# Two FP4 quantisers with their values in PSUM and their rounding constants made by ScalarE

**Profile.** The page is one execution under the profiler, slowest core; times in us unless marked ns, Lnnn a source line. Parts: engine busy times, 40 slices in busy tenths (PEclk is TensorE's granted clock), DMA queues, the critical chain, the costliest instruction groups (busy, mean ns, idle before and its releaser), DMA issues.

```text
span 278.4 us, 5533 instructions; the slowest of 8 cores (275.0 to 278.4 us)
## 1 busy us (share of the span) xinstructions
PE 232.7 (84%) x2103; PEld 161.9 (58%) x2103; DVE 218.5 (78%) x490; ACT 139.6 (50%) x268; POOL 107.9 (39%) x107
## 2 busy tenths in 40 slices
PE   1879979989896887528859969999987999899993
PEld 0433433333343573215638757878676989789992
DVE  6887767899987699989989797778886676567554
ACT  2437756788874646523545546454532252442320
POOL 5714171000011002588988888787775000100000
PEclk9999968999998999957997999999999999999998
DMA  5999900000000000000000000000000000000000
GB/s 108 246 200 186 308 28 1 4 1 3 3 1 0 4 1 0 0 0 1 2 0 2 0 4 2 0 2 2 0 2 2 2 5 0 0 2 19 0 0 21
DMA packets 9961, 8.10 MB, mean 29 GB/s; under 512 B 3600, under 2 KB 8784, under 8 KB 9936
## 3 DMA queue, kind: packets, MB, share of 16 engines
q1 hardware_dynamic: 9504, 7.74, 11.5%
q10 hardware_dynamic: 432, 0.02, 0.1%
HBM read 7.46 MB, written 0.26 MB: 28 GB/s over the span
## 4 chain that ended last, share of the span: by engine, by line
PE 50%; DVE 26%; issue 7%; POOL 7%; ACT 6%; DMA 2%; SPq 1%; ACTq 0%; DVEq 0%
PE bank L1052 44%; DVE left L956 3%; DVE left L939 3%; DVE fsum L932 2%; DVE fmin L925 2%; POOL left L537 2%; POOL left L528 2%; POOL left L530 2%; DVE right L759 2%; ACT right L625 2%; PE bank L1297 2%; DVE xn L795 1%; DMA left<-in_L_attn_W_o_u 1%; DVE fmax L926 1%; DVE right L747 1%
## 5 line engine op out<-in xcount | busy, mean ns | idle before, releaser
L1052 PE MATMUL bank<-right 128*32 128x256 f32 (+3 forms) x496 | 53.9, 371 | 6.8 <-DMA right<-NMT 2.2
L831 DVE TENSOR_REDUCE NM<-bank 128x1 f32<-128x512 f32 x64 | 40.7, 683 | 9.4 <-PE bank L1052 9.3
L1052 PEld LDWEIGHTS bank<-right 128*32 128x32 f32 (+2 forms) x496 | 20.3, 105 | 36.6 <-issue 11.8
L625 ACT ACTIVATE right<-bank 128x512 f32<-128x512 f32 x64 | 34.6, 595 | 10.3 <-PE bank L1052 10.2
L537 POOL TENSOR_TENSOR left<-left,frec 128x1024 f32<-128x1024 f32 x16 | 30.6, 1910 | 4.8 <-DVE frec L933 4.7
L669 ACT ACTIVATE left<-left 128x1024 f32<-128x1024 f32 x16 | 16.9, 1057 | 29.8 <-POOL left L530 29.8
L1052 PE MATMUL bank<-right,w 128*128 128x256 f32 x128 | 30.6, 382 | 0.3 <-DVE right L1018 0.3
L1052 PE MATMUL bank<-left,right 128*32 128x128 f32 x672 | 21.7, 275 | 5.4 <-DVE left L939 5.3
L710 ACT ACTIVATE right<-bank 128x256 f32<-128x256 f32 x32 | 12.2, 384 | 26.5 <-PE bank L1052 21.7
L1018 DVE TENSOR_TENSOR right<-right,bank 128x256 f32<-128x256 f32 x32 | 13.3, 420 | 15.3 <-ACT right L710 15.1
L1052 PEld LDWEIGHTS bank<-left,right 128*32 128x32 f32 x672 | 17.4, 110 | 13.4 <-DVE left L939 10.4
(11 more groups left out here) (209 smaller groups left out, 433.4 us busy)
## 6 DMA issues: line engine op xcount, KB each, us to landing
w<-in_L_ffn_W SPq DMA_DIRECT2D x2, 1024.0 KB, 11.9
left<-in_L_attn_Wq SPq DMA_DIRECT2D x1, 512.0 KB, 6.1
left<-in_L_attn_Wk SPq DMA_DIRECT2D x1, 512.0 KB, 7.0
wv<-in_L_attn_Wv SPq DMA_DIRECT2D x1, 512.0 KB, 5.2
wo<-in_L_attn_Wo SPq DMA_DIRECT2D x8, 64.0 KB, 4.8
right<-NMT SPq DMA_DIRECT2D x32, 1.0 KB
left<-in_L_wmod SPq DMA_DIRECT2D x1, 384.0 KB, 7.6
xin<-in_L_attn_x SPq DMA_DIRECT2D x1, 256.0 KB, 4.1
```

Source lines behind the costliest of these rows:

```text
L625: nc.scalar.activation(PT[:, 2 * (q % 2):2 * (q % 2) + 2, x, :], bank[3 + p % 3][:, :].rearrange("p (c t) -> p c t", c=2), ACT.Exp, scale= ...
L831: nc.vector.tensor_reduce(NM[:, i, h:h + 1], bank[u % 3][:, :], AX.X, ALU.max, negate=True).then_inc(S["s1_red"], 1)
L1052: return nc.tensor.matmul(o, l, r, start=start, stop=stop)
```

**Old kernel.**

| what | us |
|---|---|
| time, median of 3 runs | 278.28 (277.95 to 279.29) |
| time of the profiled execution | 280.46 |
| its span, slowest core (cores 275.0 to 278.4) | 278.4 |
| PE busy | 232.7 (84%) |
| DVE (VectorE) busy | 218.5 (78%) |
| ACT (ScalarE) busy | 139.6 (50%) |
| POOL (GpSimd) busy | 107.9 (39%) |

**Computes.**

```python
def fp4_quant_dequant(x):                  # blocks of 16 along the last dim
    xb = x.reshape(shape[:-1] + (shape[-1] // 16, 16))
    scale = jnp.maximum(jnp.max(jnp.abs(xb), axis=-1, keepdims=True) / 6.0, 1e-12)
    xn = xb / scale
    idx = jnp.searchsorted(_MID, jnp.abs(xn))   # grid 0 .5 1 1.5 2 3 4 6
    return (_GRID[idx] * jnp.sign(xn) * scale).reshape(shape)

h = silu(fp4_linear(x, w_gate)) * fp4_linear(x, w_up)     # 512 x 352
x = x + gb * fp4_linear(h, w_down)                        # h is quantised here
...
# linear attention that follows: q, k features
f = einsum(K, t); feats = maximum(concat([softmax(f), softmax(-f)]), 1e-12)
kv = cumsum(kf * v); o = (qf . kv) / (qf . cumsum(kf) + 1e-12)
```

**Patch.** The quantisers of tiles 2 and 3 use a new function. The values are kept in bank 3 or 4, as are the block maxima and reciprocals; the exponent part e stays in SBUF. ScalarE computes e' = relu(M*e - M), with M = 1.5 * 2^22, which replaces the maximum with 1; two VectorE steps then add and take away e' + M. The scale is written a second time to SBUF for the last step, which writes SBUF. The steps of the two tiles are laid out anew between the items, and the first `attend`, which writes bank 3, waits for all four quantisers.

```diff
-QUANT_STEPS = 9
+QUANT_STEPS, PSUM_STEPS = 9, 8
+MAGIC = 1.5 * 2.0 ** 22
...
-LATER = {0: ([], ["turn_h"] + ["quant_h"] * 2, ["down"]),
-         1: ([], ["quant_h"] * 3, ["down_add", "norm_a"] + ["quant_h"] * 2),
-         2: ([], ["scale_a", "turn_a", "ones1"], ["quant_h"] * 3 + ["turn_h"]),
-         3: ([], [], ["quant_h"] * 2 + ["down"]),
-         4: ([], [], ["quant_h"]),
-         5: ([], ["down_add", "norm_a"], ["quant_h"]),
+LATER = {0: ([], ["turn_h", "quant_h", "round_up"], ["quant_h", "down"]),
+         1: ([], ["quant_h"] * 2, ["down_add", "norm_a"] + ["quant_h"] * 2),
+         2: ([], ["scale_a", "turn_a", "ones1"], ["quant_h"] * 2 + ["turn_h"]),
+         3: ([], ["quant_h", "round_up"], ["quant_h", "down"]),
+         4: ([], ["quant_h"], ["quant_h"]),
+         5: ([], ["down_add", "norm_a"], []),
...
+        ROUND_BANKS = {2: bank[3], 3: bank[4]}
...
+                step(nc.gpsimd.memset(less_magic[:, :], -MAGIC))
...
+            def round_up(q):
+                act.wait_ge(S["qe_ready"], q + 1)
+                e = quant_h_scratch[0]
+                nc.scalar.activation(e, e, ACT.Relu, scale=MAGIC, bias=less_magic[:, :]).then_inc(S["qr_ready"], 1)
...
+            def quantize_psum(i):
+                b = ROUND_BANKS[i]
+                src, v, dst, e = (t.rearrange("p (b k) -> p b k", k=BLK) for t in (hh[:, i], b[:, 0:I0], hq2[:, i], quant_h_scratch[0]))
+                nb = I0 // BLK
+                amax_b, scale_b, inv_b = (b[:, o:o + nb] for o in (384, 416, 448))
+                kept = scale[:, 0:nb]
+                wide = lambda t: t.unsqueeze(2).broadcast_to([P, nb, BLK])
+                m = mark(nc.vector.tensor_reduce(amax_b, src, AX.X, ALU.max, apply_absolute_value=True))
+                yield
+                dve.wait_ge(S["dve_step"], m)
+                nc.vector.tensor_scalar(kept, amax_b, 1.0 / 6.0, EPS_Q, ALU.mult, ALU.max)
+                m = mark(nc.vector.tensor_scalar(scale_b, amax_b, 1.0 / 6.0, EPS_Q, ALU.mult, ALU.max))
+                yield
+                dve.wait_ge(S["dve_step"], m)
+                m = mark(nc.vector.reciprocal(inv_b, scale_b))
+                yield
+                dve.wait_ge(S["dve_step"], m)
+                m = mark(nc.vector.scalar_tensor_tensor(v, src, 1.0 - 2.0 ** -22, wide(inv_b), ALU.mult, ALU.mult))
+                yield
+                dve.wait_ge(S["dve_step"], m)
+                nc.vector.tensor_scalar(e.bitcast(I32), v.bitcast(I32), 0x7F800000, None, ALU.bitwise_and).then_inc(S["qe_ready"], 1)
+                yield
+                dve.wait_ge(S["qr_ready"], i - 1)
+                m = mark(nc.vector.scalar_tensor_tensor(v, e, MAGIC, v, ALU.add, ALU.add))
+                yield
+                dve.wait_ge(S["dve_step"], m)
+                m = mark(nc.vector.scalar_tensor_tensor(v, v, -MAGIC, e, ALU.add, ALU.subtract))
+                yield
+                dve.wait_ge(S["dve_step"], m)
+                nc.vector.tensor_tensor(dst, v, wide(kept), ALU.mult).then_inc(S["hq2_ready"], 1)
+                yield
...
             def attend(k):
                 i, g = k // 4, k % 4
+                if k == 0:
+                    pe.wait_ge(S["hq2_ready"], NT)
```

More of the change, by code:

```diff
@@ L262 @@
     wq_ready wd_ready yT_ps yT_ready at_ps
-    var_f rstd_f hq_ready hqT_ps hqT_ready gu_ps sg_ready hh_ready hq2_ready hdT_ps hdT_ready dn_ps dn_added
+    var_f rstd_f hq_ready hqT_ps hqT_ready gu_ps sg_ready hh_ready qe_ready qr_ready hq2_ready hdT_ps hdT_ready dn_ps dn_added
     cols_1 g1_ready wo1_ready
@@ L312, in build @@
         fsum, frec = sb("fsum", [P, 2, 16]), sb("frec", [P, 2, 16])
-        eps_f, warm = sb("eps_f", [P, 1]), sb("warm", [P, 1])
+        eps_f, less_magic, warm = sb("eps_f", [P, 1]), sb("less_magic", [P, 1]), sb("warm", [P, 1])
         lmx, lg, ls = sb("lmx", [P, NT]), sb("lg", [P, NT, E1]), sb("ls", [P, NT])
@@ L713, in _ @@
                 load=load, silu_c=silu_c, turn_wu=turn_wu, fold_qkv=fold_qkv, modulate_q=modulate_q, qkv=qkv, setup=setup, v0=v0, prep=prep,
-                maxima_turn=maxima_turn, warm_exp=warm_exp, s2=s2, pv_out=pv_out, out0_turn=out0_turn, turn_x=turn_x, gate_up=gate_up, turn_h=turn_h,
+                maxima_turn=maxima_turn, warm_exp=warm_exp, s2=s2, pv_out=pv_out, out0_turn=out0_turn, turn_x=turn_x, gate_up=gate_up, round_up=round_up, turn_h=turn_h,
                 turn_a=turn_a, f_raw=f_raw, f_exp=f_exp, value=value, turn_q=turn_q, turn_k=turn_k, divide=divide, turn_m=turn_m, router=router, gate_value=gate_value)
@@ L736, in quantize @@
                 wide = lambda t: t.unsqueeze(2).broadcast_to([n, nb, BLK])
-                magic = 1.5 * 2.0 ** 22
+                magic = MAGIC
                 m = mark(nc.vector.tensor_reduce(amax_b, src, AX.X, ALU.max, apply_absolute_value=True))
@@ L901, in quant_h @@
             def quant_h(k):
-                i = k // QUANT_STEPS
-                if k % QUANT_STEPS == 0:
-                    dve.wait_ge(S["hh_ready"], i + 1)
+                plain = 2 * QUANT_STEPS
+                i, n = divmod(k, QUANT_STEPS) if k < plain else (2 + (k - plain) // PSUM_STEPS, (k - plain) % PSUM_STEPS)
+                if n == 0:
+                    dve.wait_ge(S["hh_ready"], NT if i >= 2 else i + 1)
                     blocks = lambda t: t[:, i].rearrange("p (b k) -> p b k", k=BLK)
-                    under_way["h"] = quantize(blocks(hh), blocks(hq2), P, I0 // BLK, quant_h_scratch, S["hq2_ready"])
+                    under_way["h"] = quantize_psum(i) if i >= 2 else quantize(blocks(hh), blocks(hq2), P, I0 // BLK, quant_h_scratch, S["hq2_ready"])
                 next(under_way["h"])
```

**Effect.** Faster: a run takes 1.2% less time than it did.

The time went from 278.52 us (median of 4 runs, 277.95 to 279.29) to 275.94 us (median of 4, 275.25 to 276.47). The two medians stand in a ratio of 0.9907; the ratio estimated from the runs on record is 0.9877 (95% interval 0.9828 to 0.9926), and its interval holds both and leaves out 1. Executions in which the cores of one die ran markedly longer at a lower granted clock are left out of all times in this document. The profiled executions show more: the mean span of the eight cores fell from 276.5 to 272.4 us, that is by 4.1 us, and the slowest core's from 278.4 to 274.2 us. The profiled execution of the kernel before was its slowest, though (280.46 us against 277.95 to 279.29).

What follows compares the result with a forecast made beforehand. VectorE and GpSimd were taken to set the pace in turns from 108 to 145 us. The gains, 2.6 + 1.2 + 0.4 = 4.2 us, taken from 278.3 gave 274.1 us, range 272.2 to 276.2.

Steps and rivals of the forecast that it cites:

- The price of a step on PSUM: Quantiser steps of the last two tiles: with values in a bank, each was priced at about 0.5 us, whatever GpSimd does.
- VectorE's saving: Quantisers of the last two tiles: VectorE was to lose some 8 to 9 us of work in all.
- The first term: Tile before the last, ending just ahead of the row sum GpSimd waits 2.44 us for: path gains 2.6 us.
- way to a slower end: VectorE stalls for ScalarE's constants, first attention product starts late: two some 3 us stalls give 280 us; slower: 0.04.
- The second term: Last tile, where GpSimd then runs back to back: about 1.2 us of its remaining gaps can close.
- The third: Last tile: GpSimd's own steps get 0.4 us shorter without the collisions.
- The cap: From 128 us on, GpSimd's own work, busy 15.80 of 17.00 us, limits the rest of VectorE's possible 6 us gain.
- VectorE time saved early comes through: At 108 to 128 us, VectorE busy 18.93 of 20.00 us: time saved there shows; saved later, it mostly doesn't.
- Carried to the end: Behind 145 us nothing is changed, so the 4.2 us gain was to last to the kernel's end.

**Why the prediction was right, and where it was off.**

The main cause, shown: the long steps of the last two quantisers no longer collide with GpSimd over SBUF, because their values, maxima and reciprocals are in PSUM, so that no step has two tensor inputs in SBUF and the exponent step reads PSUM. Take as the stretch the time from the first to the ninth minimum of the attention's features on a core: 47.66 us before, 43.70 us with the change. With only these operands put back in SBUF, and the step on ScalarE and the new order of the items kept, it was 46.78 us, and the time was not measurably shorter than before (281.96 us against 281.97). So the placement in PSUM carries 3.1 of the 4.0 us. With it and the new order but all nine steps on VectorE it was 43.47 us, and a core's mean span fell by 4.0 us, from 277.8 to 273.9: the step handed to ScalarE cost 0.24 us. The other 0.9 us come without the placement. Some 0.5 us of them lie where the last tile's scaling now comes sooner, which is the new order's doing.

The Trainium skill, "SBUF — State Buffer", section "Who interferes with whom", says that VectorE and GpSimd share one pair of SBUF ports under an exclusive lock, that a VectorE instruction with two SBUF inputs contends with a GpSimd instruction that reads SBUF, and that one with at most one SBUF input, outside the two-port modes, does not. The same section says that a tensor_scalar can enter those modes, in which VectorE takes the shared pair as well. The traces agree on two inputs: a two-input step that started 0.1 us into GpSimd's 1.90 us multiply lasted 2.18 us and ended 0.38 us behind it; with one input in PSUM the same step took 0.53 us beside the same multiply. With both inputs in SBUF and GpSimd idle it took 0.53 us too, so PSUM isn't faster in itself. They agree on one input too: the tensor_scalar that takes the maximum, from SBUF to SBUF, took 0.34 us in one place and 0.94 us in another, where GpSimd was 0.3 us into a step.

Point by point:

- The price of a step on PSUM, set at 0.5 us from a product that read PSUM: right. It measured 0.51 to 0.53 us. That it holds "whatever GpSimd does" was assumed, as GpSimd was idle beside that product (its next large step comes at 110.54 us); the 0.53 us beside the multiply shows it. VectorE's saving was put at 8 to 9 us of work, and its busy time fell by 9.4 us.
- The first term, 2.6 us ahead of GpSimd's first multiply: mis-sized. It measured 1.97 us. The miss is about the 0.65 us that VectorE waits for ScalarE's constants, which the prediction named only in its way to a slower end. It had priced ScalarE's step at 0.4 us and let it hide behind other work. The step takes 0.59 us, and in this tile VectorE has nothing to do between the exponents and the step that needs the constants. Only in the last tile does a row sum of 1.21 us lie between them, and there nothing waits. With the maximum done by VectorE in 0.34 us, the first row sum started 0.24 us sooner.
- The second term, 1.2 us of gaps that GpSimd can close: too large. From the first multiply to the fourth unit's shift 0.95 us are gained, 0.80 us of it a gap that closed and 0.15 us a shorter clamp of GpSimd's. One gap of 0.59 us stays, since there GpSimd's result, the next normalisation, VectorE's row sum and GpSimd follow one another.
- The third, 0.4 us from GpSimd's own shorter steps: 0.55 us. Three of its clamps had 1.19 us and have 1.04, and one multiply had 2.00 us and has 1.90. Another 0.1 us or so lies in smaller gaps.
- The cap, that GpSimd's own work limits what the last tile can give: right. Taking another 1.55 us of VectorE work out of the last tile left the stretch at 43.70 us. That VectorE time saved early comes through is right by half: with the same three steps and the wait for ScalarE, 2.2 us, taken out of the tile before, the stretch was 1.03 us shorter.
- Left out: the scaling of the last tile stood between a mask and a minimum that GpSimd waited for. It now comes one unit sooner, and another 0.5 us is gained between GpSimd's fifth multiply and the ninth minimum. That the sum came to 3.95 us against 4.2 is in part luck: this gain, which was in no term, makes up for most of the miss in the first.
- "Carried to the end": right for seven cores of eight. From the ninth minimum to the last instruction they take 120.9 to 121.0 us, as six cores of before do. The slowest core of the profiled execution after the change took 1.6 us more there, at a lower granted clock. In the experiments this part took from 120.9 to 125.2 us, which is why a stretch shows what a time does not.
- The time: 275.94 us stands for 274.1, inside the range of 272.2 to 276.2 but near its upper end; two of the four runs (276.37 and 276.47 us) lie above it. The median fell by 2.6 us and the profiled execution's mean span by 4.1. Its mean core is steady (272.1 to 272.4 us in all four runs after the change), but the metric is the slowest core, and the start of the first minimum (106.2 to 109.8 us) and the clocks scatter between cores. How much of the difference is that, and how much that a slow execution of the kernel before was profiled, isn't shown.
- The way to a slower end, stalls at ScalarE and a late attention product: the stall exists, at 0.65 us, once; the last scaling, for which the attention product now waits, ends at 130.45 us, and that product starts at 130.89 us straight behind the feature product ahead of it, with no idle time.

Not settled: what the new order of the items is worth by itself. No kernel had it alone, and the 0.9 us that remained with the values in SBUF are its gain and that of the step on ScalarE together.

**What to carry to other kernels.**

When VectorE and GpSimd work side by side, compare the duration of one VectorE line in different places: a step of 0.52 us that takes 2.2 us elsewhere is waiting, and moving one of its two inputs to an idle PSUM bank takes the wait away. For a step with two inputs the price is the same when nothing collides (0.53 us either way); the exponent step, with one, takes 0.52 us from PSUM and 0.33 us from SBUF with no large step of GpSimd beside it (at 104.80 us in the kernel before). Shorten steps only up to where the neighbour runs without gaps; here three quantiser steps (1.55 us) less behind that point were worth nothing. A hand-over of a short step to another engine pays only if there is other work to do for the whole round trip; a 0.34 us step gave way to a 0.65 us wait.

**What the runs showed of the hardware.**

The stretch is the same to 0.04 us on all eight cores of the kernel before, and on four to seven cores of each other kernel; the others are up to 0.3 us longer. Between executions it was compared once: 43.70 us with the change and, in another session, with the last tile's three steps left out. Whole times of the kernel before scatter from 280.38 to 283.55 us in 13 runs. So a change of 1% is read far better from a stretch than from the time.

Part of what scatters goes with TensorE's clock. The windows of two cores of the profiled execution after the change, core 2 and then core 3 (length, busy us of TensorE, its weight loads, VectorE, ScalarE and GpSimd with their instructions, granted clock, DMA share, GB/s):

```profile
150.00:158.00 8.00, 6.36 (x55) 4.03 (x53) 7.52 (x16) 4.68 (x9) 6.35 (x7) 1.00 0.00 1
158.00:166.00 8.00, 7.47 (x77) 6.15 (x77) 6.01 (x11) 3.18 (x6) 5.34 (x5) 0.79 0.01 2
```

```profile
150.00:158.00 8.00, 7.54 (x66) 5.28 (x65) 7.04 (x15) 5.39 (x11) 6.44 (x6) 1.00 0.00 1
158.00:166.00 8.00, 6.73 (x93) 5.17 (x97) 6.86 (x12) 3.93 (x8) 6.00 (x6) 1.00 0.01 2
```

Both cores had TensorE busy for most of the 8 us ahead, at the full level of 2.4 GHz. Then core 2 was granted 0.79 of it on average, so part of the window at 1.2 GHz, and it came out 1.6 us later than the others, on the same program. Core 3 was granted 0.79 as well, but from 142 to 150 us, and lost nothing by it. So it matters where in the program the low clock falls. Two cores of the profiled execution before show the same loss at the same place (0.79 from 160 to 168 us). Which cores it hits did not follow from anything in these traces.
